# A decoder layer on one core: cross attention and FFN reordered into four slots per batch, with a written-out tail

**Profiler page.** The page is one execution under the profiler, slowest core; times in us unless marked ns, Lnnn a source line. Parts: engine busy times, 40 slices in busy tenths (PEclk is TensorE's granted clock), DMA queues, the critical chain, the costliest instruction groups (busy, mean ns, idle before and its releaser), DMA issues.

```text
span 898.6 us, 15351 instructions
## 1 busy us (share of the span) xinstructions
PE 842.1 (94%) x4956; PEld 689.4 (77%) x4956; DVE 670.3 (75%) x1328; ACT 499.6 (56%) x1324; POOL 542.4 (60%) x544
## 2 busy tenths in 40 slices
PE   3699999999999999999999999999999967889986
PEld 3688888888888888888888888888878843555554
DVE  7636878677777777786878687867787779888973
ACT  2545665666655756565656566656665525444431
POOL 0446867767676757675858676676776716443320
PEclk9899999999999999999999999999999999999998
DMA  7501011111100110111010101100100000000000
GB/s 249 145 29 47 13 48 27 38 32 36 36 25 24 36 36 24 31 41 36 13 48 24 36 13 48 44 28 24 25 24 24 1 1 1 1 24 13 13 24 23
DMA packets 26782, 31.67 MB, mean 35 GB/s; under 512 B 2624, under 2 KB 15168, under 8 KB 26704
## 3 DMA queue, kind: packets, MB, share of 16 engines
q1 hardware_dynamic: 26704, 30.70, 11.4%
HBM read 28.59 MB, written 2.10 MB: 34 GB/s over the span
## 4 chain that ended last, share of the span: by engine, by line
PE 80%; DVE 9%; issue 5%; POOL 3%; ACT 2%; DMA 0%; SPq 0%; POOLq 0%; DVEq 0%; ACTq 0%
PE bank L546 6%; PE bank L544 6%; PE bank L545 6%; PE bank L611 6%; PE bank L612 6%; PE bank L601 6%; PE bank L586 6%; PE bank L574 6%; PE bank L505 4%; PE bank L507 3%; PE bank L506 3%; PE bank L555 3%; PE bank L563 3%; PE bank L595 3%; PE bank L533 2%
## 5 line engine op out<-in xcount | busy, mean ns | idle before, releaser
L1602 POOL TENSOR_TENSOR qr<-qs,cst 128x512 f32<-128x512 f32 x64 | 83.1, 1298 | 152.9 <-ACT qs L951 152.9
L544 PE MATMUL bank<-wq_hi,hT_hi 128*128 128x512 f32 x256 | 110.3, 431 | 0.0
L959 ACT ACTIVATE eq<-qs,qmx 128x128 f32<-128x128 f32 x256 | 99.7, 398 | 13.9 <-DVE qmx L1273 13.9
L951 ACT ACTIVATE qs<-bank 128x512 f32<-128x512 f32 x64 | 38.2, 598 | 122.7 <-PE bank L546 122.7
L611 PE MATMUL bank<-wo_hi,oF 128*128 128x512 f32 x256 | 104.1, 407 | 0.7 <-ACT oF L984 0.7
L1273 DVE TENSOR_REDUCE qmx<-qs 128x4 f32<-128x512 f32 x64 | 43.8, 685 | 77.6 <-ACT qs L951 77.6
L546 PE MATMUL bank<-wq_hi,hT_lo 128*128 128x512 f32 x256 | 101.5, 397 | 0.0
L545 PE MATMUL bank<-wq_lo,hT_hi 128*128 128x512 f32 x256 | 100.6, 393 | 0.0
L612 PE MATMUL bank<-wo_lo,oF 128*128 128x512 f32 x256 | 100.5, 393 | 0.0
L505 PE MATMUL bank<-wkv_hi,hT_hi 128*128 128x256 f32 x256 | 87.5, 342 | 8.2 <-ACT v L900 3.5
L1595 POOL TENSOR_TENSOR qswap<-qs,cst 128x256 f32<-128x256 f32 x128 | 91.6, 738 | 0.0
(11 more groups left out here) (187 smaller groups left out, 2360.5 us busy)
## 6 DMA issues: line engine op xcount, KB each, us to landing
raw<-in_Wq SPq DMA_DIRECT2D x32, 256.0 KB, 2.8
raw<-in_Wo SPq DMA_DIRECT2D x32, 256.0 KB, 2.7
xs<-in_x SPq DMA_DIRECT2D x8, 256.0 KB, 4.4
raw<-in_Wk SPq DMA_DIRECT2D x16, 128.0 KB, 2.3
raw<-in_Wv SPq DMA_DIRECT2D x16, 128.0 KB, 2.9
ctx_sb<-in_ctxT SPq DMA_DIRECT2D x4, 512.0 KB, 6.9
out_x<-fin SPq DMA_DIRECT2D x8, 256.0 KB, 2.0
raw<-in_AT SPq DMA_DIRECT2D x4, 256.0 KB, 2.7
```

Source lines behind the costliest of these rows:

```text
L544: pe.matmul(Qp[:, :], hi[c], wq_hi[k % 2][:, c, :], start=(c == 0), stop=False)
L959: op = act.activation(eq[:, g, :], qs[:, g, :], ACT.Exp, bias=qmx[:, g:g + 1], accum_out=qsm[:, g:g + 1])
```

**Old kernel.**

| | before |
|---|---|
| time, median of 3 (lowest to highest) | 900.18 us (900.05 to 901.62) |
| profiled execution: its own time, its span | 900.8 us, 898.6 us |
| PE, PEld busy in the span | 94%, 77% |
| DVE, ACT, POOL busy in the span | 75%, 56%, 60% |
| mean granted TensorE clock | 0.986 of full |

**Reference program.**

```python
x = x + attn(layernorm(x))                       # not touched by the change
# cross attention: 16 heads of 8 channels, 32 projected keys, batch b of 8
q = conv1x1(layernorm(x), Wq, bq);  k = conv1x1(ctx, Wk, bk) @ proj_k;  v = conv1x1(ctx, Wv, bv) @ proj_v
prob = softmax(einsum('bdhn,bdhk->bhnk', q, k) / HD ** 0.5)
x = x + conv1x1(einsum('bhnk,bdhk->bdhn', prob, v), Wm, bm)
# FFN: 64 experts of rank 8, the best 16 are kept for each token
h = layernorm(x)
scores = einsum('bsr,er->bse', einsum('bsd,rd->bsr', h, Wq_w), keys)
top_vals, top_idx = top_k(scores, 16);  gate = softmax(top_vals) put back at top_idx, 0 elsewhere
z = einsum('bsd,nd->bsn', h, A_w)                # 512 = 64 x 8
x = x + einsum('bsn,on->bso', z * gate, B_w) * 2
```

**Modification.** The loop runs over the eight batches alone, and each engine's work of a step is laid out in four slots, one for each score tile. `down` and `up` are each cut in two: the four products of high parts are begun in one slot, the eight with a low part follow in a later one, and `up` has a bank of its own. The transposed tiles go to one bank instead of two. The third norm's Newton step and its application move from VectorE to ScalarE, in seven chained one-column instructions and one of 512 columns; VectorE makes the negated mean for it. The gating of `z` and the last residual move from VectorE to GpSimd, each behind a ScalarE copy out of the bank that takes the scale with it. The gate's comparison and its multiplication become one VectorE instruction, and the gate is no longer scaled by itself. What drained in three further steps is written out instruction by instruction for each engine, and the last batch has its own buffers and banks, with its gating and residual on VectorE.

```diff
+    h3T_end = at("h3T_end", [P, C, P], WOH + 20 * KB)
+    h3T_hi_end, h3T_lo_end, zgT_hi_end, zgT_lo_end = (
+        at(n, [P, C, P], WOH + (22 + 2 * i) * KB, F32R)
+        for i, n in enumerate(("h3T_hi_end", "h3T_lo_end", "zgT_hi_end", "zgT_lo_end")))
+    END = B - 1
+    h3T_of = [h3T] * END + [h3T_end]
+    h3T_hi_of, h3T_lo_of = [h3T_hi] * END + [h3T_hi_end], [h3T_lo] * END + [h3T_lo_end]
+    zgT_hi_of, zgT_lo_of = [zgT_hi] * END + [zgT_hi_end], [zgT_lo] * END + [zgT_lo_end]
...
-    b_scores, b_turned = (TQ, TE), (Sp, Lp)
+    b_scores, b_turned = (TQ, TE), Sp
+    z_of, f_of = [b_z] * END + [TQ], [Lp] * END + [TE]
...
+        def high_part(to, hi, a):
             for c in range(C):
-                pe.matmul(b_z[:, :], hi[:, c, :], wq_hi[a][:, c, :], start=(c == 0), stop=False)
-                pe.matmul(b_z[:, :], hi[:, c, :], wq_lo[a][:, c, :], start=False, stop=False)
-                mm = pe.matmul(b_z[:, :], lo[:, c, :], wq_hi[a][:, c, :], start=False, stop=(c == C - 1))
+                pe.matmul(to[:, :], hi[:, c, :], wq_hi[a][:, c, :], start=(c == 0), stop=False)
+        def low_parts(to, hi, lo, a):
+            for c in range(C):
+                pe.matmul(to[:, :], hi[:, c, :], wq_lo[a][:, c, :], start=False, stop=False)
+            for c in range(C):
+                mm = pe.matmul(to[:, :], lo[:, c, :], wq_hi[a][:, c, :], start=False, stop=(c == C - 1))
             return mm
...
+            pe.wait_ge(zT_ok, b + 1)
+            high_part(f_of[b], zgT_hi_of[b], 1)
+        def end_up(b):
             pe.wait_ge(zT_lo_ok, b + 1)
-            product(zgT_hi, zgT_lo, 1).then_inc(f_ps, 1)
-        for s in range(B + 3):
+            low_parts(f_of[b], zgT_hi_of[b], zgT_lo_of[b], 1).then_inc(f_ps, 1)
+        for s in range(B):
             fa, fb = s - 2, s - 3
-            attends, mixes, routes, leaves = s < B, 1 <= s <= B, 0 <= fa < B, 0 <= fb
-            if 1 <= s < B:
+            if s:
                 xscores(s, 0)
-            if mixes:
                 xtranspose(NT * s - 2)
-            if 1 <= s < B - 1:
+            if fb >= 0:
+                end_down(fb)
+            if 1 <= s < END:
                 query(s + 1)
-            if leaves:
+            if s:
+                xscores(s, 1)
+                xtranspose(NT * s - 1)
+            if fa >= 0:
+                tokens(fa)
+            if fb >= 0:
                 turn(fb)
-            if 1 <= s < B:
-                xscores(s, 1)
-            if mixes:
-                xtranspose(NT * s - 1)
-            if attends:
-                vtranspose(s)
-            if leaves:
-                up(fb)
-            if routes:
-                tokens(fa)
-            if attends:
-                xscores(s, 2)
-            if mixes:
+            vtranspose(s)
+            if s:
                 xmix(s - 1)
-            if routes:
+            xscores(s, 2)
+            xtranspose(NT * s)
+            if fa >= 0:
                 router_scores(fa)
-            if attends:
-                xtranspose(NT * s)
-                xscores(s, 3)
-            if routes:
-                down(fa)
-            if mixes:
+            if s:
                 xout(s - 1)
-            if attends:
-                xtranspose(NT * s + 1)
+            if fb >= 0:
+                begin_up(fb)
+            xscores(s, 3)
+            xtranspose(NT * s + 1)
+            if fb >= 0:
+                end_up(fb)
+            if fa >= 0:
+                begin_down(fa)
+        xtranspose(NT * B - 2)
+        end_down(END - 2)
+        xtranspose(NT * B - 1)
+        tokens(END - 1)
+        turn(END - 2)
+        xmix(END)
+        router_scores(END - 1)
+        xout(END)
+        begin_up(END - 2)
+        end_up(END - 2)
+        begin_down(END - 1)
+        tokens(END)
+        end_down(END - 1)
+        router_scores(END)
+        begin_down(END)
+        end_down(END)
+        turn(END - 1)
+        turn(END)
+        begin_up(END - 1)
+        end_up(END - 1)
+        begin_up(END)
+        end_up(END)
...
+        def normalise3(b):
             act.wait_ge(ve3_ok, b + 1)
-            act.activation(ln3[:, :], ve3[:, :], ACT.Ln).then_inc(ln3_ok, 1)
-            act.wait_ge(ln3_ok, b + 1)
-            act.activation(y3[:, :], ln3[:, :], ACT.Exp, scale=-0.5).then_inc(y3_ok, 1)
+            act.activation(ln3[:, :], ve3[:, :], ACT.Ln).then_inc(norm3, 1)
+            act.wait_ge(norm3, 7 * b + 1)
+            act.activation(y3[:, :], ln3[:, :], ACT.Exp, scale=-0.5).then_inc(norm3, 1)
+            act.wait_ge(norm3, 7 * b + 2)
+            act.activation(nta3[:, :], y3[:, :], ACT.Copy, scale=ve3[:, 0:1]).then_inc(norm3, 1)
+            act.wait_ge(norm3, 7 * b + 3)
+            act.activation(ntb3[:, :], nta3[:, :], ACT.Copy, scale=y3[:, 0:1]).then_inc(norm3, 1)
+            act.wait_ge(norm3, 7 * b + 4)
+            act.activation(ntc3[:, :], ntb3[:, :], ACT.Identity, scale=-0.5, bias=c15[:, 0:1]).then_inc(norm3, 1)
+            act.wait_ge(norm3, 7 * b + 5)
+            act.activation(rs3[:, :], y3[:, :], ACT.Copy, scale=ntc3[:, 0:1]).then_inc(norm3, 1)
+            act.wait_ge(norm3, 7 * b + 6)
+            act.activation(shift3[:, :], nm3[:, :], ACT.Copy, scale=rs3[:, 0:1]).then_inc(norm3, 1)
+            act.wait_ge(norm3, 7 * b + 7)
+            if b:
+                act.wait_ge(h3T_ps, b)
+            act.activation(h3[:, :], xs[:, b, :], ACT.Identity, scale=rs3[:, 0:1], bias=shift3[:, 0:1]).then_inc(h3_ok, 1)
...
+        def copy_z(b):
+            act.wait_ge(z_ps, b + 1)
             if b:
-                act.wait_ge(f_ps, b)
-            act.activation(zgT_hi[:, :, :], b_z[:, :].rearrange("p (c t) -> p c t", c=C), ACT.Copy).then_inc(zT_ok, 1)
-        for s in range(B + 3):
-            fa, fb = s - 2, s - 3
-            attends, mixes, routes, leaves = s < B, 1 <= s <= B, 0 <= fa < B, 0 <= fb
-            if 1 <= s < B - 1:
+                act.wait_ge(zg_ok, b)
+            act.wait_ge(gate_steps, 3 * b + 3)
+            act.activation(zs[:, :], b_z[:, :], ACT.Copy, scale=grz[:, 0:1]).then_inc(zs_ok, 1)
+        def copy_f(b):
+            act.wait_ge(f_ps, b + 1)
+            if b:
+                act.wait_ge(fin_ok, b)
+            act.activation(fs[:, :], f_of[b][:, :], ACT.Copy, scale=SCALING).then_inc(fs_ok, 1)
+        for s in range(B):
+            fa, fb, fc = s - 2, s - 3, s - 4
+            if s:
+                copy_xt(s - 1, 2)
+            if fc >= 0:
+                copy_f(fc)
+            if fa >= 0:
+                normalise3(fa)
+            if s:
+                xexp(NT * s)
+            if fb >= 0:
+                copy_z(fb)
+            if 1 <= s < END:
                 copy_query(s + 1)
-            if leaves:
+            if s:
+                copy_xt(s - 1, 3)
+            if fa >= 0:
+                copy_h3T(fa)
+            if fb >= 0:
                 copy_zT(fb)
-            if routes:
-                rsqrt3(fa)
-            if mixes:
-                copy_xt(s - 1, 2)
-            if 1 <= s < B:
-                xexp(NT * s)
-            if mixes:
-                copy_xt(s - 1, 3)
-            if attends:
-                copy_vT(s)
-            if 1 <= s < B:
+            if s:
                 xexp(NT * s + 1)
-            if routes:
-                copy_h3T(fa)
-            if attends:
-                xexp(NT * s + 2)
-            if mixes:
+            copy_vT(s)
+            if s:
                 copy_mix(s - 1)
-            if routes:
+            copy_xt(s, 0)
+            if fa >= 0:
                 copy_router_scores(fa)
-            if attends:
-                copy_xt(s, 0)
-            if routes:
+            xexp(NT * s + 2)
+            copy_xt(s, 1)
+            if fa >= 0:
                 exp_router(fa)
-            if attends:
-                xexp(NT * s + 3)
-            if attends:
-                copy_xt(s, 1)
+            xexp(NT * s + 3)
             if s == 0:
                 for u in units_at(N):
                     hi(u)
+        copy_xt(END, 2)
+        copy_f(END - 3)
+        normalise3(END - 1)
+        copy_z(END - 2)
+        copy_xt(END, 3)
+        copy_h3T(END - 1)
+        copy_mix(END)
+        copy_zT(END - 2)
+        copy_router_scores(END - 1)
+        normalise3(END)
+        exp_router(END - 1)
+        copy_f(END - 2)
+        copy_h3T(END)
+        copy_z(END - 1)
+        copy_router_scores(END)
+        exp_router(END)
+        copy_zT(END - 1)
+        copy_zT(END)
+        copy_f(END - 1)
...
         def choose_gate(b):
-            dve.wait_ge(marks, 5 * b + 5)
+            dve.wait_ge(marks, 4 * b + 4)
             dve.wait_ge(es_ok, b + 1)
-            dve.tensor_tensor(gt[:, :], esc[:, :], sc2[:, :], ALU.mult).then_inc(gate_steps, 1)
-            dve.wait_ge(gate_steps, 4 * b + 1)
+            if b:
+                dve.wait_ge(zg_ok, b)
+            dve.scalar_tensor_tensor(out=gt[:, :], in0=sc2[:, :], scalar=-2e38, in1=esc[:, :], op0=ALU.is_lt,
```

(261 more changed lines are left out.)

16 lines of the change are left out of this document (3 added, 13 removed).

**Effect.** The edit hardly moved the run time (-0.38%).

The kernel took 897.61 us (median of 7, 894.83 to 899.43), against 900.61 us for the kernel before, timed beside it. The ratio is 0.9962, with an interval from 0.9948 to 0.9976: faster by 0.4%, about a fifth of the 14 us that were forecast.

A forecast was written before the change was run, and what follows sets the result against it. The prediction took PE (TensorE) to become the bound at about 16.2 us a step; savings of 6.5 us in five full steps, 1 in two earlier ones and 6 in the tail sum to 13.5, giving 886 us, between 873 and 898.

The forecast's parts named there:

- That work leaves VectorE: VectorE in the loop: sheds 1.87 us a batch and small steps of an estimated 0.8 us, leaving about 12.9 us a step.
- That TensorE then becomes the bound, at 16.2 us a step: Steady loop: TensorE keeps its work and becomes the bound; a step falls from 17.5 to about 16.2 us.
- The five full steps: Steady loop: each of five full steps saves 1.3 us, 6.5 us in all.
- the two ahead of them: Two fuller steps before the five full ones: perhaps 1 us more saved.
- The tail: Last tile's maximum to end, 40 us: putting the last batch's mix and transposes first saves 6 us.
- The sum of 13.5 us: Whole kernel: savings of 6.5 us in full steps, 1 in the two before and 6 in the tail.
- The rival in the prediction: Loop: single transpose bank and GpSimd hop cost PE 2 us a step, tail gain lost, about 905 us; slower 0.10.
- ScalarE's short steps: ScalarE in the loop: five short steps at 0.2 us each, within an estimated 2.8 us of added work.
- this loss: Tail: the new order's longer norm takes back part of the gain; no separate size given.

**Why the prediction had the direction right and the size wrong.**

**What happened.** The change made the kernel faster by 3.0 us, 900.61 to 897.61 us (ratio 0.9962), where 886 us was forecast. The loop over the batches gained nothing, because its full step stayed at 17.5 us: a new chain of hand-overs from ScalarE through GpSimd to TensorE took the place of the old one. The gain lies in the written-out tail: from the last score tile's maximum to the end took 40.0 us before and 35.4 after. In it TensorE waited 5.4 us instead of 8.5, and its granted clock, 0.91 on average in the old tail, was 1.00 in the new one, which is worth 3.2 us by an estimate. With the old order of the tail put back into the changed kernel, the whole gain was gone (905.64 us). So the direction came out right by the tail alone.

**That work leaves VectorE: right.** Its busy time fell from 17.78 to 14.96 us in 20 us.

**That TensorE then becomes the bound, at 16.2 us a step: this step failed.** The figure was TensorE's busy time, and it can be reached: with the gating back on VectorE a step took 16.14 us and TensorE waited 0.2 us in it. But the sum of busy times does not say which hand-over ends last. After the change ScalarE ran the whole third norm, from 810.49 to 813.4, ahead of the exp and of the copy of `z`; GpSimd's gating came behind them, and TensorE stood for 1.36 us at the turn, which transposes the gated `z`. Before, it had stood for 1.29 us at another place, for GpSimd's low part of `h`. Three runs show that this chain set the step. With the same instructions and only the norm and its statistics moved to another place, the step was 16.38 us and the time 892.79 us (ratio 0.9910). With the gating taken out of the chain it was 16.14 us and 887.49 us (0.9857). With four more short instructions in the norm, 1.3 us, the step grew to 20.4 us and the time to 918.85 us (1.0198): by the 1.3 us itself, and for the most of the rest by a granted clock of 0.67 over the 5 us behind the longer waits.

**The terms of the sum.** The five full steps were to give 6.5 us and the two ahead of them 1 us; the loop as a whole was 0.8 us longer. By the maximum of each batch's last tile, the first three steps after the loop's start took 44.7 us together before and 44.8 after, the next three 17.5 each in both, and the last 16.5 before and 17.5 after. The tail was to give 6 us and gave 4.6. (The sum of 13.5 us, taken from 900.18, gives 886.7 and not 886.5 us.)

**The rival in the prediction.** The way to a slower time put 0.5 us of waiting into each of a step's four slots, through the single bank for the transposes and through the gating's hop over GpSimd. The wait came at one place only, 1.36 us; the transposes waited 0.2 us a step. The hop was a link of the chain, but not by itself the cause, since the step fell to 16.38 us with the hop still in place.

**ScalarE's short steps were priced too low.** A short step was put at 0.2 us, from the rows of Ln and Exp, and the norm's application at 0.6, from a copy. They took 0.29 and 0.81 us, and in the chain one short step follows the other at 0.33. The Trainium skill (ScalarE: Activation LUTs, What ACT_TABLE_LOAD costs) says that each operand given as a pointer to a column adds about 93 ns to an activation. The trace agrees: the short steps with a scale from a column take 0.29 us where Exp with a fixed scale takes 0.20, and the application, with scale and bias from columns, takes 0.81 us where a copy takes 0.60.

**Off ScalarE the step kept a wait too.** With the norm back on VectorE ahead of a softmax sum the step was 17.03 us, TensorE waited 1.16 us for GpSimd's normalising behind that sum, and the kernel took 899.18 us (ten times from 892.78 to 902.39). Behind the sum, the step was 17.05 us, TensorE waited 0.66 us for the norm itself, and the kernel took 892.45 us. Each of these places ended in a wait of 0.66 us or more; the place at the end of the step, where ScalarE had stood idle for 2.3 us, left TensorE no wait above 0.3 us.

**The tail.** Its mechanism, that the last batch's mix and transposes wait behind other batches' products, held in part: with the old order put back the tail took 43.5 us, 8.1 us more, and the kernel 905.64 us. But the prediction had no term for the clock, which is worth an estimated 3.2 us here: two of the old tail's last three products took 4.2 us each from first matmul to last where the third took 2.6, the first of them behind a wait of TensorE of 2.02 us and the second behind one of 1.41; after the change no wait of the tail was longer than 1.49 us, and the clock stayed at 1.00. In the run with the old order it fell again, to 0.66 from 870 to 875 us, behind a wait of 2.31 us. That these waits brought the clock down is inferred from the order of the rows. So that 4.6 us came near the 6 is in part luck. On the other side, the last batch's norm, on ScalarE, now takes from 873.15 to 876.07, 2.9 us, where Ln, Exp and VectorE's four instructions took 1.7 us before (876.66 to 878.35), and TensorE waits 1.49 us for it; the prediction named this loss without a price. Its 6 us was not added up from terms, so the rest of the difference can't be assigned.

**What to carry to other kernels.**

When work moves between engines in a loop whose engines all have idle time, don't take the busiest engine's busy time for the length of a step: follow the new order from where TensorE last produces something to where it next needs something back, and add what stands ahead in each engine's queue. A long chain of short instructions belongs where its engine was idle, not ahead of an instruction that another engine is waiting for; moving it, with nothing removed, was worth 1.1 us a step here. In a tail, put the last batch's dependent work ahead of other batches' products, which can fill its waits, and look at the granted clock of both tails before the gain is put down to the order of the work alone.

**What the runs showed of the hardware.**

A wait of TensorE can cost more than its length. In steps with waits of 0.87 and 1.59 us close together, the granted clock over the next 5 us was 0.67, a mean of its two levels of 2.4 and 1.2 GHz, and eight matmuls took 1.87 instead of 0.99 us; in steps with waits of 0.20 and 1.36 us it stayed at 1.00. The lengths of the waits alone do not tell when it falls: in the tail after the change, waits of 0.92, 0.57 and 1.07 us within 4 us left it at 1.00. The Trainium skill (TensorE: Matmul & The Clock Gate, What's actually happening) says that the slow level is the default and that activity releases it, which agrees with the fall behind the idle stretch.

A one-column VectorE multiply took 0.87 instead of 0.16 us, and a 512-column one with two column operands 1.26 instead of 0.55, when each ran beside a GpSimd multiply; that the overlap is the cause is inferred. The Trainium skill (SBUF — State Buffer, SBUF: two separate sides) says that VectorE and GpSimd share one pair of ports, which one holds for a whole instruction while the other blocks, for VectorE instructions with two inputs from SBUF or in a two-port mode. The trace agrees for the first of the two, which ends at 811.79 us, together with the GpSimd instruction beside it. The second ends at 813.10, 0.29 us behind its GpSimd multiply (812.81), which is sooner than its 0.55 us would allow if it had stood still until then.
